# Two-layer graph network, last stage: sums 18 turns ahead instead of 20, and the leading piece of a frame turned within one turn

## What was changed

The sums run 18 turns ahead. The frame's last sums then fall into turn 5 of the frame before it (they fell into turn 3). The load of the leading piece, which waits for all twelve stores of its frame, goes from the start of turn 5 to the end of turn 6, and the load of the second piece from the start of turn 6 to that of turn 7. The first half of the leading piece is turned in turn 7, where the second was, and the second half at the end of the same turn 7, behind the last matmuls of the turn. The third piece and the loads of the rows for the values stay where they are.

```diff
--- before.py
+++ after.py
@@ -1665,7 +1665,7 @@
         HH = SN // 2
         GT = H * WN
         AHEAD, WEIGH, GATHER, NODE = 4, 2, 3, 3
-        LEAD = SBW + 8
+        LEAD = SBW + 6
         BANKS, XR, OR, AR, IR = 3, 32, 15, 25, 75
         src = s.sb("src", [P, G2 * P], I32)
         row = s.sb("row", [P, G1 * P])
@@ -1774,7 +1774,8 @@
         y_done = s.sem("y_done")
         y_out = s.sem("y_out")
 
-        TURNS = {1: (0, 2, 0), 2: (0, 2, 1), 6: (1, 0, 0), 7: (1, 0, 1), 10: (1, 1, 0), 11: (1, 1, 1)}
+        TURNS = {1: (0, 2, 0), 2: (0, 2, 1), 7: (1, 0, 0), 10: (1, 1, 0), 11: (1, 1, 1)}
+        BOTH = 7
         W_LOADS = 6
         TABLES = 10
         EARLY = 320
@@ -2087,6 +2088,8 @@
                             queries_keys(*ahead(-1, x))
                         if x in TURNS and TURNS[x][0]:
                             turn_rows(0, *TURNS[x][1:])
+                        if x == BOTH:
+                            turn_rows(0, 0, 1)
                         return
                     v = i * SBW + x
                     scores(v, i, x)
@@ -2114,6 +2117,8 @@
                         sums(k, c, q)
                     if past(v, GATHER):
                         gather(v - GATHER, i - (x < GATHER), (x - GATHER) % SBW)
+                    if x == BOTH and another(i):
+                        turn_rows(i + 1, 0, 1)
 
                 each(eng, turn)
                 for v in range(NV, NV + GATHER):
@@ -2246,8 +2251,10 @@
                 def turn(k, r, i, x):
                     relate_rows(k, r)
                     now = -1 if i is None else i
-                    if x in (5, 6, 9) and another(now):
-                        load_sums(now + 1, (5, 6, 9).index(x))
+                    if i is None and x == 6:
+                        load_sums(0, 0)
+                    if x in (7, 9) and another(now):
+                        load_sums(now + 1, (x - 5) // 2)
                     if x in (7, 11) and another(now):
                         load_rows(now + 1, (x - 7) // 4)
                     if x == 3 and i is not None:
@@ -2257,6 +2264,8 @@
                             copy_qk(*ahead(-1, x))
                         if x in TURNS and TURNS[x][0]:
                             copy_rows(0, *TURNS[x][1:])
+                        if x == BOTH:
+                            copy_rows(0, 0, 1)
                         return
                     v = i * SBW + x
                     if x == 8:
@@ -2282,6 +2291,10 @@
                         copy_gt(v - WEIGH, (x - WEIGH) % SBW)
                     if past(v, GATHER):
                         copy_u(v - GATHER, i - (x < GATHER), (x - GATHER) % SBW)
+                    if x == 6 and another(i):
+                        load_sums(i + 1, 0)
+                    if x == BOTH and another(i):
+                        copy_rows(i + 1, 0, 1)
                     if x == NODE + 3 and past(i, 1):
                         deviations(i - 1)
```

## What the kernel has to compute

```python
transformed = einsum('ni,rio->rno', x, W) + b[:, None, :]      # 6 relations
agg = zeros((6, num_nodes, 256)).at[edge_types, dst].add(transformed[edge_types, src])
s = transpose(agg, (1, 0, 2))                                   # 6 rows a node
q, k, v = split(s @ in_proj_w.T + in_proj_b, 3, axis=-1)        # 4 heads of 64
probs = softmax(einsum('nrhd,nshd->nhrs', q, k) / sqrt(64), axis=-1)
attn = einsum('nhrs,nshd->nrhd', probs, v)
aggregated = (attn @ attn_out_w.T + attn_out_b).mean(axis=1)
out = (aggregated + x) @ proj_w.T + proj_b
x = layernorm(x + out)
```

## The kernel as it stood

| | before |
|---|---|
| median of 3 runs | 5271.36 us (5268.57 to 5273.56) |
| profiled execution, its own time | 5270.6 us |
| span of the trace | 5268.8 us |
| TensorE matmul busy | 4702.6 us (89%) |
| VectorE busy | 4009.3 us (76%) |
| GpSimd busy | 3463.1 us (66%) |
| ScalarE busy | 2494.0 us (47%) |
| first and last matmul of the scores | 2997.0 and 5236.7 us into the span |

### Profiler output for the unedited kernel

How to read it: one execution, slowest core, us unless ns; L and a number is a source line. 1 busy time by engine, 2 the same in 40 slices (tenths; PEclk the granted TensorE clock), 3 DMA queues, 4 the chain that set the end, 5 groups by cost and what they waited for, 6 DMA issues and landing times. The chain is left out here.

```text
span 5268.8 us, 135717 instructions
## 1 busy us (share of the span) xinstructions
PE 4702.6 (89%) x35890; PEld 3306.4 (63%) x35891; DVE 4009.3 (76%) x12083; ACT 2494.0 (47%) x9191; POOL 3463.1 (66%) x3692
## 2 busy tenths in 40 slices
PE   7688888888888888887996799999999999999998
PEld 4466666666666666666553466666666666666665
DVE  7587888888888888887775677777777777777773
ACT  5454555555555555554220144444444444444444
POOL 5576777777777777775444777666666666666650
PEclk9899999999999999999998899999999999999998
DMA  6688888888888888886665555555545555554541
GB/s 206 200 251 252 249 246 247 249 246 247 250 246 248 248 248 247 246 241 181 206 225 157 156 163 150 152 148 142 157 140 158 143 147 150 145 152 140 154 120 34
DMA packets 530784, 1012.12 MB, mean 192 GB/s; under 512 B 78704, under 2 KB 316228, under 8 KB 530482
## 3 DMA queue, kind: packets, MB, share of 16 engines
q0 software_dynamic: 222064, 682.28, 44.2%
q1 hardware_dynamic: 183208, 177.93, 10.5%
q10 hardware_dynamic: 125274, 149.65, 9.6%
HBM read 877.62 MB, written 135.15 MB: 192 GB/s over the span
## 5 line engine op out<-in xcount | busy, mean ns | idle before, releaser
L936 POOL DMA_INDIRECT at_kv<-kv_rows,at_idx x1760 | 1676.2, 952 | 558.1 <-issue 470.7
L1916 POOL DMA_INDIRECT rm_xg<-tx_rows,rm_src x1568 | 1492.2, 952 | 727.4 <-issue 364.3
L2329 DVE SCALAR_TENSOR_TENSOR rm_acc<-rm_acc,rm_kp,rm_pa 126x256 f32<-126x256 f32 x1875 | 898.0, 479 | 435.4 <-PE rm_pa L1963 312.3
L1963 PE MATMUL rm_pa<-rm_xg,rm_oh 128*126 x3750 | 1015.3, 397 | 61.2 <-ACT rm_kp L2236 37.9
L1963 PEld LDWEIGHTS rm_pa<-rm_xg,rm_oh 128*126 128x126 f32 x3750 | 650.0, 190 | 339.9 <-issue 243.0
L1033 PE MATMUL at_p_k<-g_ident,at_kv 128*128 128x128 f32 x3520 | 481.7, 281 | 324.7 <-DMA at_kv<-kv_rows,at_idx 310.3
L1127 ACT ACTIVATE at_ex<-at_p_s,at_ntop 128x128 f32<-128x128 f32 x1760 | 501.2, 367 | 339.8 <-DVE at_ntop L1205 338.1
L1223 DVE SCALAR_TENSOR_TENSOR at_acc<-at_acc,at_fac,at_p_o 128x129 f32<-128x129 f32 x1760 | 612.1, 348 | 59.2 <-ACT at_fac L1133 11.2
L1033 PEld LDWEIGHTS at_p_k<-g_ident,at_kv 128*128 128x128 f32 x3520 | 391.4, 143 | 390.9 <-DMA at_kv<-kv_rows,at_idx 278.5
L2137 ACT ACTIVATE rm_pr<-rm_psc,rm_ntop 126x126 f32<-126x126 f32 x1200 | 421.7, 364 | 369.6 <-DVE rm_ntop L2356 197.4
L1976 PE MATMUL rm_pq<-rm_xt,rm_wt 128*128 128x504 f32 x1200 | 583.9, 610 | 0.0
(11 more groups left out here) (315 smaller groups left out, 6895.3 us busy)
## 6 DMA issues: line engine op xcount, KB each, us to landing
at_row<-rows ACTq DMA_DIRECT2D x220, 256.0 KB
agg_rows<-rm_acc SPq DMA_DIRECT2D x300, 126.0 KB
rm_st<-agg_rows ACTq DMA_DIRECT2D x75, 504.0 KB
rm_srow<-agg_rows ACTq DMA_DIRECT2D x75, 504.0 KB
tx_rows<-up_tx SPq DMA_DIRECT2D x49, 768.0 KB, 3.6
at_kv<-kv_rows,at_idx POOLq DMA_INDIRECT x1760
rm_xg<-tx_rows,rm_src POOLq DMA_INDIRECT x1568
sums<-at_acc SPq DMA_DIRECT2D x196, 64.5 KB
```

The source lines that it names most:

```text
L936: eng.indirect_dma_start(out=kv[j][:, c, 16:16 + KV], out_offset=None, in_=t.kv, in_offset=bass.IndirectOffsetOnAxis(ap=idx[:, o:o + 1], a ...
L1916: eng.indirect_dma_start(out=xg[:, g % XR, :], out_offset=None, in_=t.tx, in_offset=bass.IndirectOffsetOnAxis(ap=of[:, g:g + 1], axis=0),) ...
L1963: eng.matmul(p_a[q % BANKS][0:WR, 0:D], oh[:, q % OR, :], xg[:, bass.ds(at[q], 1), :].rearrange("p g c -> p (g c)"), start=True, stop=True ...
L2329: v_.scalar_tensor_tensor(acc[:, q % AR, :], acc[:, (q - 1) % AR, :], kp[0:WR, q % AR:q % AR + 1], p_a[q % BANKS][0:WR, 0:D], ALU.mult, AL ...
```

## Measured

New time over old: 1.0119, so slower.

The changed kernel takes 5335.62 us as the median of 4 runs (5327.99 to 5340.89); the kernel before took 5272.46 us in the same runs. The ratio is 1.0119, with a 95% interval of 1.0107 to 1.0131: the change makes the kernel slower by 63 us. The forecast was 5285 us with a range of 5263 to 5302 us.

The account below looks back on a forecast made before the run. The prediction took TensorE as the limit once scores have begun, with GpSimd's gathers pacing the stage before that. Its terms summed as 5271.4 - 7.7 + 21.4 = 5285.1 us, with a range of 5263 to 5302 us.

Parts of the forecast that it names:

- The gain of the lead: Lead-in and last turns: two lead-in turns fewer save 12.3 us, two turns now carrying sums return 4.6; net 7.7 us off.
- TensorE waits 0.89 us for the late load in each frame: Turn 7: the leading piece's load takes 5.38 us against 4.49 us available, so 24 frames lose 21.4 us in all.
- The two more issues near turn 7's exponentials: ScalarE near turn 7: two more load issues close to the exponentials, left unpriced but said to lean towards slower.
- The second half's transposes are neutral: Leading piece's second half: its four transposes only change turns, so their TensorE work was claimed to be neutral.

## Looking back

### Why the prediction was wrong

The direction was right, the size was not: 5285 us was forecast, with a range up to 5302 us, and 5335.6 us was measured. The loss has two main causes of about the same size. One is that ScalarE issues two more loads ahead of the exponentials of turn 7 (the softmax of that turn's scores), which makes the turn 1.4 us longer in each frame; the forecast gave the issues no price and put a wait of TensorE for the landing load in their place. The other is that the change moves ScalarE's loop by seven instructions, after which each jump back of the loop costs turn 0 about 1.5 us; the forecast didn't have it. The kernel before takes 5270 us. By what the runs changed one after another:

| change made | us | step |
|---|---|---|
| both halves of the leading piece in one turn, loads as before | 5260.1 | -9.5 |
| its load to the end of turn 6, the second one to turn 7 | 5297.5 | +37.4 |
| the lead from 20 to 18 turns, ScalarE's code kept in its place | 5302.9 | +5.4 |
| ScalarE's code seven instructions further ahead, as it falls with the change | 5335.6 | +32.7 |

The last number is from other runs than the three above it; by ratios to the kernel before the steps are -0.14%, +0.67%, +0.13% and +0.53%. The third lies within the uncertainty of the runs. Of the last, 26 us lie in frames 2 to 22 of the profiled executions, the 21 frames that are entered by the loop's jump (the looped frames).

**The gain of the lead: 12.3 us off, 4.6 us back, 7.7 us net.** This step failed too: with all else equal the shorter lead made the kernel 5.4 us slower, which is no clear change, and not 7.7 us faster. Both terms are there. From the first gather to the fourth scored turn the stage took 172.5 and 175.5 us in the two kernels with 18 turns of lead and 184.5 to 188.3 us in the six with 20, about 12 us less. Frame 23, whose turns now carry more sums, took 78.6 and 79.5 us instead of 71.0 to 73.4, which is about 7 us rather than 4.6: a turn without sums takes 4.9 us in the last frame (58.8 / 12), and the forecast took 5.34 us from one pair of projections. What the sum lacked is that the looped frames don't stay as they are. With all other edits equal (both halves in turn 7, late loads, ScalarE's code in its old place) they took 1970.0 instead of 1959.3 us, 10.7 us more, which shows in turn 6 (7.01 against 6.69 us) and turn 0 (8.79 against 8.52 us), and the first two frames 2.3 us more. So the gain was spent. Why turns 6 and 0 lose with the shorter lead stays open.

**TensorE waits 0.89 us for the late load in each frame, 21.4 us in all.** This step failed, though a wait of that kind is there. The transposes of turn 7 start 5.14 us instead of 4.49 us after the last copy of turn 6 with the new order at 20 turns of lead, so they come 0.65 us later on average (4.5 to 6.4 us after the copy, by frame). But the wait for the load is mostly not what ends last. The next thing TensorE needs is ScalarE's copy of the shares (the attention weights summed for each node, rm_shr), which stands behind the exponentials. Ahead of those ScalarE now makes three transfer issues where it made one, around two table loads of 1.28 us each; the exponentials start 4.69 us after the copy instead of 3.20 us, and the transpose of the shares at 6.44 us instead of 4.97. In one middle frame TensorE began the piece's transposes at 5.07 us and the shares' transpose at 6.29 us, and what it waited for in between was ScalarE's copy. With the three issues there but none of them for a piece needed soon, turn 7 took 8.82 us; with the late load among them 8.94; with neither 7.44. The crowd alone makes 1.38 us of the 1.50, and the wait for the landing adds 0.12 to it, because it lies in its shadow. What the late load would cost without the crowd was not measured.

**The two more issues near turn 7's exponentials, "which I don't price but which lean the same way".** They were the main term, some 33 us (24 x 1.38) of the 37 us that the new places of the loads cost. ScalarE is busy for only 47% of the span, but issues don't count as busy time, and in this turn it had no slack: the exponentials already followed a table load with no idle time before them in the kernel before.

**The second half's transposes are neutral.** Where they now stand they cost 0.04 us a frame (turn 8 took 6.91 us instead of 6.87), but in turn 6 they had cost 0.34 us. With the halves alone moved the kernel took 5260.1 us, 0.9986 of the kernel before (0.9976 to 0.9995).

**What no step had: the loop's jump back.** The change takes two lead-in turns out of the code ahead of the loop, and with that ScalarE's loop begins at about its instruction 1020 instead of 1027, with a closing branch at 1349 instead of 1355. Since then ScalarE has come back from each of the 21 jumps 5.88 us instead of 1.08 us after its last copy, so that the exponentials of turn 0 start at 6.12 instead of 4.45 us. Seven idle instructions ahead of the changed stage brought the return back to 1.04 us and the time to 5302.9 us. 249 of them ahead of the unchanged stage, which place its loop equally far from a multiple of 256, gave 5.94 us and 5317.2 us against 5269.75. The placing alone does it, without any other part of the change. With 218 of them, about 35 instructions short of the multiple, ScalarE was back after 3.65 us, and since the exponentials wait for VectorE until 4.45 us anyway, the time stayed at 5266.8 us.

The instruction queue tells the same. The changed kernel moved 285 packets of 8 KB, and 180 with the seven idle instructions: five fewer for each jump. (The kernel before, with two turns more of lead, moved 201.) In the 7 us behind the last copy the queue starts 2.1 packets on average where ScalarE comes back after 1.04 or 1.08 us, 4.1 where it comes back after 3.65 us, and 5.1 where it takes 5.9 us. The first begins 0.9 us after the copy, and ScalarE's return falls within 0.5 us of a packet's start: at about 3.5 us in the one case and 5.8 us in the other. So the late returns go with two and three packets more, one behind the other, each some 2.4 us after the last. The profile doesn't say which engine a packet is for; that these are ScalarE's is inferred from their number and place.

The Trainium skill, "Runtime: NRT & Kernel Launch", section "Instruction fetch mechanics", gives the mechanism: two blocks of 256 instructions are held, and a branch out of them has to wait for its target. A body of 329 instructions that begins just after a multiple of 256 lies in two blocks, and one that begins just before it in three; with that rule the runs agree. Why 35 instructions ahead of the multiple need one packet less before ScalarE is back than 4 do was not tried by itself.

### What to carry to other kernels

Before a turn's transfer issues are moved, ask what ScalarE does behind them and whether TensorE waits for that: here two more issues made the turn 1.4 us longer in every frame, while the load's own 5.4 us added only 0.12 us to that. The same experiment took an issue out of another turn and won 1.10 us there, so where issues stand is worth trying. If a loop's code moves, even by a few instructions ahead of it, look at the first instruction of each engine behind the jump and at the packets of the instruction queue, and compare with the code padded back to its old place before the change itself is judged. A late return costs only what isn't covered by another engine's lateness.

### What the runs showed of the hardware

- ScalarE's return from a loop's jump took 1.04 to 1.08 us, 3.65 us or 5.88 to 5.94 us for the same loop of about 329 instructions, by where its code lay, and the kernel's time followed only in the last case. Behind the slower returns stood two and three packets more of the instruction queue, 8 KB each.
- A transfer issue of ScalarE shows 0.33 to 0.6 us in the timeline, but two more of them ahead of the exponentials moved these by 1.46 us (3.12 to 4.58 us after the copy), and one issue less in turn 9, which also has the two stores of the output, made that turn 1.10 us shorter.
- A releaser that the profile names can be chance: "DVE rm_acc" is named for ScalarE's idle 5.76 us after the change and for 6.40 us in the unchanged kernel with 249 idle instructions, and the wait went away with seven idle instructions, while VectorE's work stayed the same.
